# Two-layer latent transformer on one core: expert weights' parts and transposes issued in the head loop, and layer 1's input normalised by ScalarE

## What was changed

VectorE makes the f16 parts of one expert weight in each of the items 40 to 59: `w_out` (40 to 47), `w_in` (48 to 55), then `w1` and `w2` of layer 1's experts 0 and 1. The DMA queue transposes the parts of `w_out` in items 41 to 48 and those of layer 1 in items 57 to 60; a transpose moves 2 x 512 columns of f16, that of the probabilities 2 x 768, twice an item. The fold after the loop is then 12 f16 products for each expert. In layer 1, ScalarE normalises the input with a shift that GpSimd computes, GpSimd adds the normalised input to the stream, and the addition of a bias row moves behind layer 1's expert 4 on GpSimd. Transposes that only keep TensorE running are placed otherwise.

```diff
+W_OUT_ITEM = 40
+W_IN_ITEM = W_OUT_ITEM + 8
+W1_ITEM = W_IN_ITEM + 8
...
-        wparts = phl[:, :, :, :].rearrange("p a j n -> p (a j n)")[:, 0:2 * 4 * FF]...
+        wparts = sb("wparts", [P, 2, 4, FF], F16)
...
 @block.sync
+            def w_out_T(e):
+                sp.wait_ge(w_out_parts_ready, e + 1)
+                src = wparts[:, e // 2 % 2, 2 * (e % 2):2 * (e % 2) + 2, :].rearrange("p i n -> p (i n)")
+                sp.dma_start_transpose(w_outT[:, e, :, :, :].rearrange("p i f n -> p (i f) n"), src).then_inc(w_outT_landed[e % 4], 16)
...
             for n in range(ITEMS):
                 probs_T(n)
...
-                e = n - (ITEMS - 8)
+                e = n - W_IN_ITEM
                 if e in (0, 1):
                     load(sp, w1n[:, e, :, :], w1_v[:, e, :, :], w1_loaded[e])
                     load(sp, w2n[:, e, :], w2_v[:, e, :], w2_loaded[e])
+                if W_OUT_ITEM < n <= W_OUT_ITEM + E:
+                    w_out_T(n - W_OUT_ITEM - 1)
+                if W1_ITEM < n <= W1_ITEM + 4:
+                    expert_T(*divmod(n - W1_ITEM - 1, 2))
...
 @block.gpsimd
+            def hidden_shift(c):
+                v = slice(4 * c, 4 * c + 4)
+                pool.wait_ge(hidden_rstd_ready, c + 1)
+                pool.tensor_tensor(shift[:, v], minus_mean[:, v], rstd[:, v], ALU.mult).then_inc(hidden_shift_ready, 1)
+            def x_plus_norm(c):
+                v = slice(4 * c, 4 * c + 4)
+                pool.wait_ge(hidden_norm_ready, 4 * c + 4)
+                pool.tensor_tensor(x_cur[:, v, :], x_cur[:, v, :], xn[:, v, :], ALU.add).then_inc(x_plus_norm_ready, 1)
...
             rsqrt_half(1, rms_var_ready, 2, rms_rstd_ready, rstd2, var2)
+            x_plus_norm(0)
+            x_plus_norm(1)
-            low_weights(0)
-            low_weights(1)
             for c in range(2):
                 rsqrt_half(c, norm_var_ready, 3 + c, norm_rstd_ready)
-            pool.wait_ge(x1_ready, NT)
-            pool.tensor_tensor(xb[:, :, :], x_cur[:, :, :], rows1[:, 3, :]..., ALU.add).then_inc(xb_ready, 1)
             for e in range(2, E):
                 low_weights(e)
+                if e == 4:
+                    pool.wait_ge(x1_ready, NT)
+                    pool.tensor_tensor(xb[:, :, :], x_cur[:, :, :], rows1[:, 3, :]..., ALU.add).then_inc(xb_ready, 1)
...
 @block.scalar
-            attended_high(ITEMS - 3)
-            w_out_T(0)
-            w_out_T(1)
...
-            for e in range(4, E):
-                w_out_T(e)
-                if e in (4, 6):
-                    high_weights(e // 2 - 2)
+            for n in range(ITEMS - 3, ITEMS):
+                attended_high(n)
...
+            def hidden_normalise(c):
+                act.wait_ge(hidden_shift_ready, c + 1)
+                for t in range(4 * c, 4 * c + 4):
+                    nc.scalar.activation(xn[:, t, :], x_cur[:, t, :], ACT.Identity, bias=shift[:, t:t + 1],
+                                         scale=rstd[:, t:t + 1]).then_inc(hidden_norm_ready, 1)
             scale_experts(6)
+            hidden_normalise(0)
...
             queries_and_gate(0)
+            hidden_normalise(1)
             exp1(0)
...
+                hidden(e, s, 1)
                 if e + 2 < E:
                     high_weights(e + 2)
-                hidden(e, s, 1)
...
 @block.vector
+            def parts(src, high, low, s):
+                link(nc.vector.tensor_copy(high, src))
+                nc.vector.tensor_tensor(low, src, high, ALU.subtract).then_inc(s, 1)
...
                 if n > LAG:
                     accumulate(n - LAG - 1)
+                if W_OUT_ITEM <= n < W_IN_ITEM:
+                    e = n - W_OUT_ITEM
+                    dve.wait_ge(w_out_loaded, 32 * E)
+                    if e >= 4:
+                        dve.wait_ge(w_outT_landed[e % 4], 16)
+                    parts(w_out_sb[:, e, :], w_out_part(e, 0), w_out_part(e, 1), w_out_parts_ready)
+                if W_IN_ITEM <= n < W1_ITEM:
+                    e = n - W_IN_ITEM
+                    dve.wait_ge(w_in_loaded, 32 * E)
+                    parts(w_in_sb[:, e, :, :]..., w_in_part(e, 0), w_in_part(e, 1), w_in_parts_ready)
+                if W1_ITEM <= n < W1_ITEM + 4:
+                    e, w = divmod(n - W1_ITEM, 2)
...
+                    parts(src, wparts[:, e, 2 * w, :], wparts[:, e, 2 * w + 1, :], first_w_parts_ready)
...
             def gate_bias(c):
...
-                v = x_cur[:, 4 * c:4 * c + 4, :]
-                step(nc.vector.tensor_tensor(v, v, xn[:, 4 * c:4 * c + 4, :], ALU.add))
...
-            half_variances(0, LN_EPS, hidden_var_ready)
+            minus_means(0)
+            hidden_variances(0)
             add_pair(3, range(4))
             rms(0)
-            normalise(0, x_cur, hidden_norm_ready)
...
             half_variances(1, LN_EPS, norm_var_ready)
+            low_hidden(0, 0, True, (0,))
             dve.wait_ge(norm_rstd_ready, 4)
             normalise(1, x_cur, norm_ready)
...
 @block.tensor
-            def w_out_T(e):
-                if e >= 2:
-                    pe.wait_ge(w_outT_copied, e - 1)
-                for f in range(FT):
-                    last = transpose(bank(e % 2, f * P, (f + 1) * P), w_out_sb[:, e, f * P:(f + 1) * P])
-                last.then_inc(w_outT_made, 1)
             def w_in_out(e):
-                if e + 1 < E:
-                    w_out_T(e + 1)
-                pe.wait_ge(w_outT_copied, e + 1)
                 for f in range(FT):
-                    last = mm(bank(2 + e // 4, ...), w_in_sb[:, e, f, :], woT[:, e % 2, f, :], start=f == 0, stop=f == FT - 1)
+                    high, low = (w_in_part(e, i)[:, f * P:(f + 1) * P] for i in range(2))
+                    mm(dst, high, w_outT[:, e, 0, f, :], start=f == 0, stop=False)
+                    mm(dst, high, w_outT[:, e, 1, f, :], start=False, stop=False)
+                    last = mm(dst, low, w_outT[:, e, 0, f, :], start=False, stop=f == FT - 1)
                 last.then_inc(moe0_made, 1)
...
             def expert_0():
                 up(0, 0, 0)
+                keep_clock(8, 4)
                 norm_T(16, 1, bank(7))
-                keep_clock(18, 4)
+                keep_clock(8, 4)
                 down(0, 0, 0, True)
```

More of the change, by code:

```diff
@@ L88, in transformer_program @@
         w_out_sb = mid
-        woT = sb("woT", [P, 2, FT, D])
+        w_outT = mid[:, :, :].rearrange("p e f -> p (e f)").bitcast(F16).rearrange("p (e i f n) -> p e i f n", e=E, i=2, f=FT)
+        w_in_last = sb("w_in_last", [P, 2, 2, FF], F16)
+        early16 = early[:, :].bitcast(F16).rearrange("p (e i n) -> p e i n", e=E - 2, i=2)
         moe0h = sb("moe0h", [P, E, D], F16)
@@ L122, in transformer_program @@
         w2n = sb("w2n", [P, 2, FF])
-        wparts = phl[:, :, :, :].rearrange("p a j n -> p (a j n)")[:, 0:2 * 4 * FF].rearrange("p (s w n) -> p s w n", s=2, w=4)
+        wparts = sb("wparts", [P, 2, 4, FF], F16)
         wT = sb("wT", [P, 2, 4, FF], F16)
@@ L151, in transformer_program, with w_in_part, w_out_part @@
         O_PS = bank(7, 0, SQ)
+        def w_in_part(e, i):
+            return early16[:, e, i, :] if e < E - 2 else w_in_last[:, e - E + 2, i, :]
+        def w_out_part(e, i):
+            return wparts[:, e // 2 % 2, 2 * (e % 2) + i, :]
         def sems(names):
@@ L185, in transformer_program @@
         logits_made, gate_gap_ready, gate_tanh_ready, gates_ready = sems("logits_made gate_gap_ready gate_tanh_ready gates_ready")
-        w_outT_made, w_outT_copied, moe0_made = sems("w_outT_made w_outT_copied moe0_made")
+        w_out_parts_ready, w_in_parts_ready, moe0_made = sems("w_out_parts_ready w_in_parts_ready moe0_made")
+        w_outT_landed = [sem(f"w_outT_landed{i}") for i in range(4)]
         moe0_high_ready, moe0_low_ready = sems("moe0_high_ready moe0_low_ready")
@@ L195, in transformer_program @@
         hidden_var_ready, hidden_rstd_ready, hidden_norm_ready = sems("hidden_var_ready hidden_rstd_ready hidden_norm_ready")
+        hidden_shift_ready, x_plus_norm_ready = sems("hidden_shift_ready x_plus_norm_ready")
         rms_var_ready, rms_rstd_ready, normed_ready = sems("rms_var_ready rms_rstd_ready normed_ready")
@@ L201, in transformer_program @@
         probs1T_made, probs1T_ready, attended1_made, x1_ready = sems("probs1T_made probs1T_ready attended1_made x1_ready")
-        expert_w_high_ready, expert_w_low_ready = sems("expert_w_high_ready expert_w_low_ready")
+        first_w_parts_ready, expert_w_high_ready, expert_w_low_ready = sems(
+            "first_w_parts_ready expert_w_high_ready expert_w_low_ready")
         expert_w1T_landed = [sem("expert_w1T_landed_a"), sem("expert_w1T_landed_b")]
@@ L314, in half_out, with expert_T @@
                 load(sp, w_out_sb[:, e, f], A["L0_ffn_w_out"][e][:, f], w_out_loaded)
+            def w_out_T(e):
+                sp.wait_ge(w_out_parts_ready, e + 1)
```

(117 more changed lines are left out.)

## The program it belongs to

```python
x = x + L0_xattn(ctx, ln(x))     # 16 heads of 64, keys = 512 context + 256 latents
x = x + L0_ffn(ln(x))            # 8 experts, top 2
x = x + L1_xattn(ln(x), ctx)     # one head of 128, gated, causal over the latents
x = x + L1_ffn(ln(x))            # 8 experts, top 2, gelu, layer norm at the end

# L0_ffn
for e in range(8):
    h = xt @ w_in[e].T                       # (1024,128) x (128,512), no activation
    y = y + gates[:, e:e+1] * (h @ w_out[e].T)
# L1_xattn
normed = rmsnorm(hidden) * norm_w            # hidden = ln(x)
out = (1 - alpha) * hidden + alpha * attention(normed)
# L1_ffn
y = gelu(flat @ w1[e].T + b1[e]) @ w2[e].T + b2[e]
```

## Where the time went without the edit

| what | value |
|---|---|
| median of 3 runs | 528.86 us (527.62 to 529.63) |
| profiled execution, its own time | 527.56 us |
| its span | 525.7 us |
| TensorE (PE) busy | 482.4 us, 92% |
| ScalarE (ACT) busy | 401.5 us, 76% |
| VectorE (DVE) busy | 383.9 us, 73% |
| GpSimd (POOL) busy | 269.5 us, 51% |
| granted TensorE clock, mean | 0.982 |
| chain that ended last | PE 62%, DVE 11%, ACT 4%, DMA 3%, issue 3%, POOL 2% |

### One profiled run, no edit

The page is one execution under the profiler, slowest core; times in us unless marked ns, Lnnn a source line. Parts: engine busy times, 40 slices in busy tenths (PEclk is TensorE's granted clock), DMA queues, the critical chain, the costliest instruction groups (busy, mean ns, idle before and its releaser), DMA issues.

```text
span 525.7 us, 11518 instructions
## 1 busy us (share of the span) xinstructions
PE 482.4 (92%) x4085; PEld 364.7 (69%) x4085; DVE 383.9 (73%) x980; ACT 401.5 (76%) x780; POOL 269.5 (51%) x208
## 2 busy tenths in 40 slices
PE   5768989999999999999999999898879789999993
PEld 4446757777777777777777777794557576676763
DVE  5857656766776776776776777468878669898988
ACT  4898788998998998998998998655635636678772
POOL 4577566766766766776766776513640132111102
PEclk9699999999999999999999999999999979999999
DMA  7678799999998998986997999800061002265101
GB/s 198 142 174 159 149 250 190 186 198 181 198 194 172 191 208 170 184 178 146 164 177 132 181 230 184 171 1 0 3 125 36 2 1 64 66 125 91 41 22 42
DMA packets 244025, 69.97 MB, mean 133 GB/s; under 512 B 225808, under 2 KB 242560, under 8 KB 243968
## 3 DMA queue, kind: packets, MB, share of 16 engines
q1 hardware_dynamic: 242064, 68.57, 64.6%
q10 hardware_dynamic: 1904, 0.66, 0.5%
HBM read 12.58 MB, written 0.52 MB: 25 GB/s over the span
## 4 chain that ended last, share of the span: by engine, by line
PE 62%; DVE 11%; ACT 4%; DMA 3%; issue 3%; POOL 2%; DVEq 0%; ACTq 0%; POOLq 0%
PE ps L1234 16%; PE ps L1252 6%; PE ps L1254 6%; PE ps L1253 6%; DMA ptT<-phl 3%; PE ps L1162 3%; PE ps L1509 2%; PE ps L1511 2%; PE ps L1510 2%; PE ps L1494 2%; PE ps L1496 2%; PE ps L1495 2%; ACT probs L509 1%; PE ps L1323 1%; PE ps L1452 1%
## 5 line engine op out<-in xcount | busy, mean ns | idle before, releaser
L380 POOL TENSOR_TENSOR phl<-probs,phl 128x768 f16<-128x768 f32 x128 | 210.2, 1643 | 100.2 <-ACT phl L517 100.2
L825 DVE TENSOR_REDUCE neg_max<-ps 128x1 f32<-128x768 f32 x128 | 121.8, 952 | 40.4 <-PE ps L1234 40.0
L509 ACT ACTIVATE probs<-ps,neg_max 128x768 f32<-128x768 f32 x128 | 115.7, 904 | 7.6 <-DVE neg_max L825 2.7
L517 ACT CAST phl<-probs 128x768 f16<-128x768 f32 x128 | 106.5, 832 | 8.8 <-DMA ptT<-phl 5.1
L1234 PE MATMUL ps<-kv,qkh 128*128 128x512 f16 (+1 forms) x512 | 105.5, 329 | 6.7 <-ACT qkh L503 3.2
L1252 PE MATMUL ps<-ptT,kv 128*128 128x256 f16 x384 | 104.7, 273 | 3.4 <-issue 2.0
L1253 PE MATMUL ps<-ptT,kv 128*128 128x256 f16 x384 | 104.7, 273 | 0.0
L1254 PE MATMUL ps<-ptT,kv 128*128 128x256 f16 x384 | 104.7, 273 | 0.0
L1234 PEld LDWEIGHTS ps<-kv,qkh 128*128 128x128 f16 x512 | 46.8, 98 | 28.1 <-ACT qkh L503 6.7
L1234 PE MATMUL ps<-kv,qkl 128*128 128x512 f16 (+1 forms) x256 | 63.2, 329 | 0.0
L694 ACT ACTIVATE ptT<-ps,b1c 128x512 f32<-128x512 f32 x64 | 41.1, 684 | 24.1 <-PE ps L1496 13.7
(11 more groups left out here) (182 smaller groups left out, 947.4 us busy)
## 6 DMA issues: line engine op xcount, KB each, us to landing
ptT<-phl SPq DMA_TRANSPOSE x128, 3.4
w_in_sb<-in_L_ffn_w_in SPq DMA_DIRECT2D x16, 128.0 KB, 2.7
mid<-in_L_ffn_w_out SPq DMA_DIRECT2D x16, 128.0 KB, 2.5
w1n<-in_L_ffn_w SPq DMA_DIRECT2D x8, 256.0 KB, 3.1
w2n<-in_L_ffn_w SPq DMA_DIRECT2D x8, 256.0 KB, 3.8
w<-in_L_xattn_Wkv SPq DMA_DIRECT2D x1, 896.0 KB, 7.8
ctx_sb<-in_ctx SPq DMA_DIRECT2D x3, 256.0 KB, 6.6
w<-in_L_xattn_Wq SPq DMA_DIRECT2D x1, 448.0 KB, 3.4
```

The lines of the kernel that those rows point to most:

```text
L380: pool.tensor_tensor(lo, probs[:, j, :], hi, ALU.subtract).then_inc(probs_low_ready, 1)
L509: nc.scalar.activation(probs[:, j, :], S_PS[j][:, 0:NK], ACT.Exp, bias=neg_max[:, j:j + 1], accum_out=den[:, 2 * (n % 8) + j, :]).then_inc ...
L517: nc.scalar.copy(phl[:, n % 2, j, 0:NK], probs[:, j, :]).then_inc(probs_high_ready, 1)
L825: nc.vector.tensor_reduce(neg_max[:, j:j + 1], S_PS[j][:, 0:NK], op=ALU.max, axis=AX.X, negate=True).then_inc(max_ready, 1)
```

## On the chip

Change in run time: +0.91%.

The changed kernel takes 533.54 us, the median of 4 runs (532.65 to 534.19), where the kernel before takes 528.70 us (527.62 to 529.63) on the same chip: a ratio of 1.0091, 95% interval 1.0067 to 1.0116. It is slower by about 4.8 us. The profiled execution took 532.65 us, its span 530.8 us, against 525.7 us before.

A forecast was written before the change was run, and what follows sets the result against it. The prediction took TensorE as the loop's limit, the DMA engines close behind, and a chain after it; 8 us lost and 11 us or a little more won gave about 525 us, range 514 to 536.

The forecast's parts named there:

- 8 us lost in the loop: In the loop: 6 us charged for the added DMA transposes and 2 us for VectorE's added work in 20 items.
- 11 us won behind it: After the loop: 4 us from the fold, 3 us from two VectorE groups, 2 us from fewer transposes, 2 us from VectorE's lost work.
- 1.4 us of room an item: In the loop: VectorE, with 70.4 us of work in 100, has room for about 1.1 us more; 2 us charged.
- The DMA charge: In the loop: each added transpose 0.8 us too much in 12 items, partly absorbed by four slots of probabilities; 6 us.
- the price of a full queue: Loop, 60 to 130 us: at DMA share 1.02, 14 items took 70 us, 5.0 us each, so a full queue costs time.
- the strongest way to a slower time: In the loop: VectorE's parts, stalled by GpSimd, delay the maxima about 0.7 us more in 20 items; 539 us; slower overall 0.28.
- The fold of the expert weights in f16: After the loop, 8 experts: twelve f16 passes take 0.66 us each expert, saving 5 us, of which 4 are taken.
- two groups of VectorE instructions beside GpSimd: Layer 1: four products at 3.88 us and four normalisations at 3.13 us, each group 1.1 us undisturbed; 3 us won for both.
- the shorter row of transposes that keep TensorE running: After the loop: fewer clock-keeping transposes among the 22 that took 4.96 us; 2 us won.
- VectorE's work handed to ScalarE and GpSimd: After the loop: VectorE loses a normalisation and additions; 2 us won.

## Review

### Why the prediction missed: the loop was charged by room, and the loss went by place

The prediction was 525 us, faster by about 4 us; the kernel takes 533.5 us and is slower. It summed 8 us lost in the loop and 11 us won behind it, which makes 3 us and thus nearer 526 us. Behind the loop 9.2 us were won. In the loop 14.3 us were lost. The loop's charge is what failed, in its size and in its kind. That the time still lies between 514 and 536 us owes to the width of the range and not to the account of the loop.

**The main cause.** VectorE cuts one weight into f16 parts in each of 20 items, at a place between the addition to the stream and the next item's first maximum. That place lies on a ring through VectorE and ScalarE: first maximum, exponential, high part of the probabilities, high and low part of the attended values, addition, parts, next first maximum. The ring took 5.48 us, of which the parts were 1.23 us; without them it is 4.25 us, 0.33 us under the 4.58 us that TensorE sets. So each plain item, one that computes no part of a new pair of heads, lost 0.9 us; items with such a part or right behind one lost 0.7 to 0.8 us or nothing, 0.7 us came back behind item 60, and the loop lost 14.3 us. With the two instructions added alone to the kernel before, at the same place, the loop lost 14.2 us and the kernel took 541.3 us against 527.9 us. With the two instructions of the whole change moved up by a few lines, into the 1.0 us that VectorE waits in each item, the plain items lost nothing and the kernel took 525.1 us against 527.9 us.

**The step that failed.** The prediction gave VectorE "1.4 us of room an item" from its 70.4 busy us in 100, found that about 1.1 us of work would fit, and charged 2 us for 20 items. The room was there (VectorE idles 1.0 us an item even after the change) but not where the work was put. The Trainium skill, "PSUM — Partial Sum Buffer", section "Engine vs sequencer instructions", says that the queues of ScalarE, VectorE and GpSimd are strictly first in, first out. The trace agrees: the next first maximum starts as the subtraction ends, at 309.87 us, and ScalarE has been idle for 1.32 us before the first exponential of that item.

**The DMA charge.** The prediction took a busy share of 0.88 as near the limit and charged 6 us for 12 more transposes. With the transposes alone added to the kernel before, the eight in items 41 to 48 raised the share from 0.83 to 1.09 between 230 and 280 us, and no item came later by 0.1 us. That kernel took 534.7 us against 527.9 us all the same, but its loss begins behind item 60, where the last four transposes stand beside loads that the change issues eight items earlier; in the changed kernel nothing is lost there. In the change, items 49 to 56, which have no such transpose, lost 5.9 us (from 5.5 to 11.4 us behind), and items 41 to 48, which have one each, 5.2 us. The prediction also took the 5.0 us an item between 60 and 130 us in the kernel before, at a share of 1.02, for the price of a full queue. The trace bears out little of that: items 8 to 21 there took 70.3 us and items 40 to 53, which stand at the same places in the pattern of pairs of heads, 68.4 us. The difference is in item 8 alone, where ScalarE waited 2.2 us for a transpose; the eight items from 89.9 to 128.7 us took 38.8 us at a share of 0.97, as did those from 245.1 to 283.9 us at 0.83. The Trainium skill, "Perfetto Trace Analysis", section "Identifying the Most-Contended Engine", calls occupancy misleading for the 16 DMA engines; the trace agrees, by the share of 1.09 without loss.

**GpSimd's share.** The prediction named, as the strongest way to a slower time, VectorE's parts stalled by GpSimd, and priced it at 539 us. In the changed kernel the parts did cost, but hardly through stalls: each subtraction took 0.692 us, and the cast 0.52 to 0.59 us on average, where it took 0.42 us at its shortest. It was mostly GpSimd that waited, off the ring, as its two subtractions of one item show:

```profile
301.82 1.65 POOL L409 TENSOR_TENSOR phl<-probs,phl 128x768 f16<-128x768 f32 x1 [1.33 <-ACT phl L559]
303.85 2.12 POOL L409 TENSOR_TENSOR phl<-probs,phl 128x768 f16<-128x768 f32 x1 [0.38 <-ACT phl L559]
```

The second starts 0.07 us behind VectorE's subtraction (303.78 to 304.47 us) and takes 0.47 us more than the first. By the Trainium skill, "SBUF — State Buffer", section "SBUF: two separate sides", a pair of ports that VectorE shares with GpSimd is an exclusive lock: of a VectorE instruction with two inputs in SBUF, or in a two-port mode, and one of GpSimd that reads SBUF, the one that starts second waits for the whole of the first. The traces agree in direction: GpSimd's instruction was 0.47 us longer behind VectorE's, and a subtraction of VectorE that started behind GpSimd's, with the parts moved up, was 1.33 us longer (its lines are in the last section). Both are a little less than what the other instruction still had to run, 0.62 and 1.47 us.

**Behind the loop.** The fold of the expert weights in f16 was to win 4 us: 3.9 us were won between the loop's end and the first router's logits (14.3 to 10.4 us behind), and the twelve f16 products of an expert took the 0.66 us that were put for them. For two groups of VectorE instructions beside GpSimd 3 us were put: four products with the scaling of layer 1's normalised input went from 3.88 to 2.83 us, with GpSimd's new additions beside them, and the four normalisations from 3.13 to 1.03 us once the bias addition had gone; that is 3.2 us. For the shorter row of transposes that keep TensorE running 2 us were put, and for VectorE's work handed to ScalarE and GpSimd 2 us more. Together with the two above, 7 us were forecast from the logits to the end, and 5.3 us came (10.4 to 5.1 us behind); how they divide among these last edits was not tested by runs. Part of it is the clock. In the kernel before, TensorE stood idle for 3.8 us ahead of four transposes that the experts need and 18 that only keep it running. Over these it was granted 0.50 of full speed, the lower of its two levels, 1.2 and 2.4 GHz, and the 18 took 4.05 us. In the changed kernel eight of 16 stand ahead of that wait; it was granted full speed, and the 16 took 2.08 us, of which 1.04 us behind the wait. The wait itself had also become shorter, about 2.2 us from the work before to the four transposes, since the normalisations were faster; which of the two kept the clock up was not tested. The kernel before (two lines of its timeline, and the window), then the window of the changed kernel:

```profile
422.80 1.11 PE L1162 MATMUL ps<-ident,early 128*128 128x128 f32 x4 [3.77 <-DVE early L895]
423.71 4.05 PE L1162 MATMUL ps<-ident 128*128 128x128 f32 x18
422.80:427.60 4.80, 4.80 (x23) 4.74 (x24) 4.73 (x7) 2.25 (x4) 1.81 (x2) 0.50 0.00 0
```

```profile
427.80:431.90 4.10, 2.58 (x21) 2.10 (x20) 3.94 (x9) 3.05 (x6) 0.82 (x1) 1.00 0.00 0
```

**Still open.** With the parts in the better place the loop still lost 5.1 us by item 60; with the parts alone at that place it lost 4.4 us in the same items, so all but 0.7 us of it comes from VectorE's two instructions without any transposes. There the stalls by GpSimd that the prediction named do occur. Five of the forty instructions, in items 40, 41, 44, 49 and 52, started while a subtraction of GpSimd was running and took 1.33 us more (three subtractions) or 0.81 us more (two casts), 5.6 us in all; at the first maximum behind each of them the kernel falls back by a further 1.2 to 1.9 us. The five in the changed kernel with the parts moved up:

```profile
225.19 2.02 DVE L881 TENSOR_TENSOR wparts<-mid,wparts 128x512 f16<-128x512 f32 x1
231.32 2.02 DVE L881 TENSOR_TENSOR wparts<-mid,wparts 128x512 f16<-128x512 f32 x1
247.76 1.23 DVE L880 CAST wparts<-mid 128x512 f16<-128x512 f32 x1
271.70 2.02 DVE L881 TENSOR_TENSOR early<-w_in_sb,early 128x512 f16<-128x512 f32 x1
288.83 1.23 DVE L880 CAST early<-w_in_sb 128x512 f16<-128x512 f32 x1
```

How much of the 5.1 us is these stalls and how much the place itself in such items was not separated, and no other place was tried.

### What to carry to other kernels

Before work is added to an engine of a software pipeline, follow the ring that its place in program order closes, through every engine, and compare its length with the item time of the bounding engine: the difference is the free room there (0.33 us here), not the engine's idle share (1.4 us by the same profile). The same two instructions cost 0.9 us a plain item ahead of the next maximum and nothing in a plain item in the gap where the engine already waits. In a few other items they met GpSimd there and took up to 2.02 us instead of 0.69. Where a stretch behind a loop gets shorter by moving work into the loop, the loop's price is paid in every item, here 20 times.

### What the runs showed of the hardware that was not expected

With eight more transposes the DMA engines' busy share stood at 1.09, at 207 GB/s, over 50 us in which TensorE was busy 49.7 us and no item was late; 0.88 is thus no sign of a queue near its limit here. VectorE's subtraction from two SBUF operands kept its 0.692 us beside GpSimd in all 20 items of the change, while GpSimd's own went from 1.65 to 2.12 us in an item; with the parts moved up, three of them took 2.02 us instead, each behind a subtraction of GpSimd that was running. One of them, and GpSimd's beside it:

```profile
271.25 0.42 DVE L880 CAST early<-w_in_sb 128x512 f16<-128x512 f32 x1
271.43 1.74 POOL L409 TENSOR_TENSOR phl<-probs,phl 128x768 f16<-128x768 f32 x1 [0.83 <-ACT phl L559]
271.70 2.02 DVE L881 TENSOR_TENSOR early<-w_in_sb,early 128x512 f16<-128x512 f32 x1
```
